# Convolution, attention and mixture of experts on one core: gate rows sent in quarters, a new order, the conv bias moved into the border, and a sigmoid made of exp and ln

### What is the reference?

```python
y = _ln_last(x.transpose(0, 2, 3, 1), ln2d_w, ln2d_b).transpose(0, 3, 1, 2)
y = jnp.einsum('bchw,oc->bohw', y, inproj_w) + inproj_b[None, :, None, None]
y = lax.conv_general_dilated(y, dw2d_w[:, None, :, :], (1, 1), ((1, 1), (1, 1)), ...) + dw2d_b[None, :, None, None]
...
r = r @ ssm_in_w.T + ssm_in_b
a, g = jnp.split(r, 2, axis=-1)
r = a * jax.nn.sigmoid(g)
```

### What was edited?

Four edits, made together.

1. *Broadcast in quarters.* The read of the gate rows is eight DMAs of 128 KB, two for each pair of experts, with a semaphore for each pair; `gated(n)` waits for its own pair's.
2. *Border instead of bias step.* `z_out` writes the product straight into the inside of `zpad`; the border, where the padding must be zero after the bias, is set to minus the bias by two POOL steps (`borders_less_bias`). The bias reaches the result through `conv_b`, the tap sum times the bias plus the convolution's bias, as the addend of the first tap.
3. *Sigmoid from exp and ln.* exp(-ln(1 + exp(-g - b))): three ACT instructions of the table that is loaded already, each waiting for the one before, and no table loads around them.
4. *New order* on ACT, PE, DVE and POOL, and other numbers of `keep_clock`.

```diff
-                for half in range(2):
-                    e0 = half * (E // 2)
+                for e0 in range(0, E, 2):
                     for q in range(2):
-                        rows = gate_mem[h, q * E + e0:q * E + e0 + E // 2, :]
-                        sp.dma_start(wbc[q * C:(q + 1) * C, h, e0:e0 + E // 2, :],
...
+                        rows = gate_mem[h, q * E + e0:q * E + e0 + 2, :]
+                        sp.dma_start(wbc[q * C:(q + 1) * C, h, e0:e0 + 2, :],
...
+                            .then_inc(Q[f"wbc_in{e0 // 2}"][h], 16)
+            def borders_less_bias():
+
+                pool.wait_ge(S["in_b_ok"], 1)
+                pool.wait_ge(S["zeros_ok"], 1)
+                for edge in (zpad[:, :, 0:H + 2:H + 1, :], zpad[:, :, 1:H + 1, 0:W + 2:W + 1]):
+                    nc.gpsimd.tensor_scalar(edge, edge, in_b[:, 0:1], -1.0, ALU.add, ALU.mult).then_inc(S["border_ok"], 1)
...
-                act.wait_ge(S["ssm_b_ok"], 2)
-                nc.scalar.activation(gate_s[:, h, q, :], (psA, psB)[q][:, h, L:2 * L], ACT.Sigmoid, bias=ssm_b[:, 1:2])\
+                act.wait_ge(S["ssm_nb_ok"], 1)
+                nc.scalar.activation(gate_s[:, h, q, :], (psA, psB)[q][:, h, L:2 * L], ACT.Exp, bias=ssm_nb[:, :],
+                                     scale=-1.0).then_inc(S["expg_ok"], 1)
+                act.wait_ge(S["expg_ok"], 2 * h + q + 1)
+                nc.scalar.activation(gate_s[:, h, q, :], gate_s[:, h, q, :], ACT.Ln, bias=1.0).then_inc(S["lng_ok"], 1)
+                act.wait_ge(S["lng_ok"], 2 * h + q + 1)
+                nc.scalar.activation(gate_s[:, h, q, :], gate_s[:, h, q, :], ACT.Exp, scale=-1.0)\
                     .then_inc(S["sig_ok"], 1)
...
-            nc.scalar.preload_act_table_set("sigmoid_and_others")
-            gate_high()
             ssm_gate(0, 0)
             ssm_gate(0, 1)
+            w1_high(0)
             ssm_gate(1, 0)
             ssm_gate(1, 1)
-            nc.scalar.preload_act_table_set("natural_log_exp_and_others")
...
             hidden_gelu(19)
+            gate_tanh(1)
             hidden_gelu(20)
...
             hidden_gelu(23)
-            gate_tanh(1)
...
             def convolution(h):
 
                 pe.wait_ge(S["z_ok"], h + 1)
+                pe.wait_ge(S["border_ok"], 2)
...
-            keep_clock(7, psB[:, 0, :])
+            keep_clock(4, psB[:, 0, :])
...
             hidden(12)
             hidden(13)
+            hidden(14)
             output(8)
...
             output(13)
-            hidden(14)
             hidden(15)
...
-                nc.vector.tensor_tensor(z_n[:, h, :], psM[:, h, 0:L], rstd[:, h, :], ALU.mult).then_inc(S["zn_ok"], 1)
-                dve.wait_ge(S["zn_ok"], h + 1)
                 dve.wait_ge(S["zeros_ok"], 1)
+                nc.vector.tensor_tensor(zpad[:, h, 1:H + 1, 1:W + 1], psM[:, h, 0:L].rearrange("p (y x) -> p y x", x=W),
+                                        rstd[:, h, :].rearrange("p (y x) -> p y x", x=W), ALU.mult)\
+                                            .then_inc(S["z_ok"], 1)
...
-                nc.vector.tensor_scalar(y, z, w, cols(V_CONV_B), ALU.mult, ALU.add).then_inc(Q["taps"][h], 1)
+                dve.wait_ge(S["border_ok"], 2)
+                dve.wait_ge(S["convb_ok"], 1)
+                nc.vector.tensor_scalar(y, z, w, conv_b[:, :], ALU.mult, ALU.add).then_inc(Q["taps"][h], 1)
...
-                dve.wait_ge(Q[f"wbc_in{e // (E // 2)}"][h], 32)
+                dve.wait_ge(Q[f"wbc_in{e // 2}"][h], 32)
```

More of the change, by code:

```diff
@@ L209, in conv_attention_moe @@
             rows_ok""".split()
-        pair_names = "x_in cen_ps sq_ok var_ps t_lnv t_rstd c_norm t2T_ps t2_stats t2_mv t2_rstd t2_norm taps gate_chain rows_out wbc_in0 wbc_in1".split()
+        pair_names = "x_in cen_ps sq_ok var_ps t_lnv t_rstd c_norm t2T_ps t2_stats t2_mv t2_rstd t2_norm taps gate_chain rows_out wbc_in0 wbc_in1 wbc_in2 wbc_in3".split()
         S = {n: sem(n) for n in names + once_per_pair}
@@ L367, in _ @@
             bad_dirs(0, 1)
+            share_of_rows()
+            mask_of_heads()
+            bad_dirs(1, 0)
             wrap_columns(1)
-            ones_beside_values()
-            bad_dirs(1, 0)
-            small_constants()
             bad_out(0)
             bad_dirs(1, 1)
+            ones_everywhere()
+            bad_out(1)
             attention_residual(0)
-            bad_out(1)
+            ones_beside_values()
+            small_constants()
+            token_rsqrt(0)
             attention_residual(1)
-            token_rsqrt(0)
             token_rsqrt(1)
@@ L562, in _ @@
             squares(0, 1)
+            query_out(0)
+            head_rstd(0)
+            w1_high(1)
             center_squares(2, 1)
-            head_rstd(0)
             rsqrt(2, 1, LN_EPS_TOKEN)
             nc.scalar.preload_act_table_set("gelu_and_others")
-            query_out(0)
-            w1_high(2)
-            w1_high(3)
+            gate_high()
             squares(1, 0)
@@ L867, in _ @@
             column(1)
+            keep_clock(2, psB[:, 0, :])
             centered(2, 0, x1)
-            keep_clock(5, psT[:, 1, :])
+            query_transpose()
+            keep_clock(2, psB[:, 0, :])
             variance(2, 0)
             outproj(1)
-            keep_clock(1, psT[:, 1, :])
+            keys_values(0)
             query_product(0)
-            keys_values(0)
-            keep_clock(2, psT[:, 1, :])
+            keep_clock(9, psT[:, 0, :])
             centered(2, 1, x1)
-            keep_clock(2, psM[:, 1, :])
+            head_products(0)
             variance(2, 1)
-            keep_clock(5, psM[:, 1, :])
-            head_products(0)
+            keep_clock(4, psB[:, 0, :])
+            retrieval(0)
             keys_values(1)
-            retrieval(0)
+            projection(0)
             query_product(1)
-            projection(0)
-            keep_clock(4, psB[:, 0, :])
+            keep_clock(3, psB[:, 0, :])
             t2_to_tokens(0)
-            keep_clock(8, psB[:, 0, :])
+            keep_clock(10, psB[:, 0, :])
             head_products(1)
@@ L892, in _ @@
             hidden(0)
+            logits(0)
+            projection(1)
             hidden(1)
-            projection(1)
             hidden(2)
-            logits(0)
+            t2_to_tokens(1)
             hidden(3)
             hidden(4)
-            t2_to_tokens(1)
             output(0)
@@ L940, in z_out, with conv_bias @@
                 dve.wait_ge(Q["t_rstd"][h], 1)
[L941 to L942 removed]
                 dve.wait_ge(S["zeros_ok"], 1)
+                nc.vector.tensor_tensor(zpad[:, h, 1:H + 1, 1:W + 1], psM[:, h, 0:L].rearrange("p (y x) -> p y x", x=W),
+                                        rstd[:, h, :].rearrange("p (y x) -> p y x", x=W), ALU.mult)\
+                                            .then_inc(S["z_ok"], 1)
+            def conv_bias():
+                dve.wait_ge(S["early_in"], 16)
+                nc.vector.tensor_reduce(tap_sum[:, :], cols(V_CONV, 9), AX.X, ALU.add).then_inc(S["tapsum_ok"], 1)
+                dve.wait_ge(S["tapsum_ok"], 1)
                 dve.wait_ge(S["in_b_ok"], 1)
[L945 to L946 removed]
+                nc.vector.scalar_tensor_tensor(out=conv_b[:, :], in0=tap_sum[:, :], scalar=in_b[:, 0:1],
+                                               in1=cols(V_CONV_B), op0=ALU.mult, op1=ALU.add).then_inc(S["convb_ok"], 1)
             def normalise(n, h, dst):
@@ L1250, in _ @@
             centering()
+            conv_bias()
             z_out(0)
@@ L1262, in _ @@
             conv_sum(1)
+            normalise(1, 0, norm_c)
             weight_sums()
-            normalise(1, 0, norm_c)
             normalise(1, 1, norm_c)
+            gated_u(0, 0)
             kv_weights()
-            gated_u(0, 0)
             gated_u(0, 1)
+            kv_bias_parts()
             gated_u(1, 0)
-            gate_low()
-            ln_weights()
+            w1_low(0)
             gated_u(1, 1)
-            kv_bias_parts()
             clean_dirs(0, 0)
@@ L1278, in _ @@
             clean_dirs(1, 1)
-            w1_low(0)
             normalise(2, 0, xa_c)
-            residual(1)
+            ln_weights()
             square_sums(0, 0)
             square_sums(0, 1)
+            residual(1)
             kv_scaled(0, 0)
             kv_scaled(0, 1)
+            head_matrix(0)
             normalise(2, 1, xa_c)
-            head_matrix(0)
+            with_query_input(0)
             w1_low(1)
-            with_query_input(0)
             square_sums(1, 0)
@@ L1292, in _ @@
             tokens_after_attention(0)
+            gate_low()
             stats(0)
@@ L1300, in _ @@
             w1_low(2)
-            w1_low(3)
             tokens_after_attention(1)
+            stats(1)
             largest(0)
@@ L1305, in _ @@
             gate_parts(0)
-            stats(1)
+            w1_low(3)
             normalised_copies(1)
```

62 lines of the change are left out of this document (31 added, 31 removed).

### What did one profiled run look like?

The page is one execution under the profiler, slowest core; times in us unless marked ns, Lnnn a source line. Parts: engine busy times, 40 slices in busy tenths (PEclk is TensorE's granted clock), DMA queues, the critical chain, the costliest instruction groups (busy, mean ns, idle before and its releaser), DMA issues.

```text
span 93.7 us, 1430 instructions
## 1 busy us (share of the span) xinstructions
PE 82.7 (88%) x438; PEld 53.4 (57%) x438; DVE 54.6 (58%) x168; ACT 54.6 (58%) x112; POOL 23.1 (25%) x48
## 2 busy tenths in 40 slices
PE   3999999989999999898879999998998979919950
PEld 1488874676674355464426588665885646606620
DVE  4007973599967495449569927836245756046270
ACT  4279517999445545599595399706991649000810
POOL 6546000012154205011041000050001805509700
PEclk9999999999999999999999999999999999999999
DMA  1999400000000000000000000000188000891001
GB/s 33 233 364 417 185 0 0 0 7 0 3 0 3 0 0 0 0 0 0 0 0 7 0 0 0 0 0 0 26 238 194 7 0 7 234 213 59 1 0 56
DMA packets 2008, 5.36 MB, mean 57 GB/s; under 512 B 305, under 2 KB 977, under 8 KB 1873
## 3 DMA queue, kind: packets, MB, share of 16 engines
q1 hardware_dynamic: 1856, 5.19, 18.0%
q10 hardware_dynamic: 144, 0.09, 0.4%
HBM read 4.98 MB, written 0.29 MB: 56 GB/s over the span
## 4 chain that ended last, share of the span: by engine, by line
PE 42%; DVE 15%; issue 12%; DMA 12%; ACT 11%; POOL 4%; SPq 1%; DVEq 0%; POOLq 0%; ACTq 0%
DMA wbc<-gate_mem 9%; PE psA L684 5%; PE psM L829 4%; PE psB L621 4%; ACT hs L517 4%; DMA gate_mem<-gate_rows_sb 3%; DVE norm_d L982 3%; POOL rstd L343 2%; DVE prod L1221 2%; PE psA L707 2%; PE psT L632 2%; PE psA L813 2%; PE psB L716 2%; PE psB L720 2%; PE psA L709 2%
## 5 line engine op out<-in xcount | busy, mean ns | idle before, releaser
L517 ACT ACTIVATE hs<-psA,early 128x512 f32<-128x512 f32 x16 | 11.1, 692 | 16.6 <-PE psA L814 13.9
L829 PE MATMUL psM<-hs,w_sb 128*64 128x256 f32 x128 | 14.9, 383 | 2.4 <-DVE prod L1221 2.4
L829 PEld LDWEIGHTS psM<-hs,w_sb 128*64 128x64 f32 x128 | 8.7, 137 | 8.1 <-DVE prod L1221 3.6
L1221 DVE SCALAR_TENSOR_TENSOR prod<-psM,early,wbc 128x256 f32<-128x256 f32 x16 | 6.8, 474 | 8.7 <-DMA wbc<-gate_mem 5.5
L517 ACT ACTIVATE hs<-psB,early 128x512 f32<-128x512 f32 x16 | 11.1, 693 | 0.0
L621 PE MATMUL psB<-warm 128*128 128x512 bf16 x26 | 7.9, 447 | 1.5 <-DVE warm L935 1.5
L356 POOL TENSOR_TENSOR acc<-acc,prod 128x512 f32<-128x512 f32 x5 | 6.4, 1278 | 4.3 <-DVE prod L1221 3.8
L813 PE MATMUL psA<-xh,w_hl 128*128 128x512 f32 x16 | 7.1, 446 | 0.1
L814 PE MATMUL psB<-xl,w_hl 128*128 128x512 f32 x16 | 6.3, 396 | 0.0
L814 PE MATMUL psA<-xl,w_hl 128*128 128x512 f32 x16 | 6.3, 395 | 0.0
L813 PE MATMUL psB<-xh,w_hl 128*128 128x512 f32 x16 | 6.3, 395 | 0.0
(11 more groups left out here) (209 smaller groups left out, 186.4 us busy)
## 6 DMA issues: line engine op xcount, KB each, us to landing
wbc<-gate_mem SPq DMA_DIRECT2D x8, 256.0 KB, 4.4
w_nat<-in_w_dram SPq DMA_DIRECT2D x1, 1024.0 KB, 7.7
late<-in_late_dram SPq DMA_DIRECT2D x1, 616.0 KB, 5.6
w_sb<-in_w_dram SPq DMA_DIRECT2D x1, 512.0 KB, 8.5
ssm_in<-in_ssm_dram SPq DMA_DIRECT2D x1, 320.0 KB, 4.1
x_sb<-in_x_chan_dram SPq DMA_DIRECT2D x2, 128.0 KB, 2.4
out_dram<-fin SPq DMA_DIRECT2D x2, 128.0 KB, 1.7
early<-in_early_dram ACTq DMA_DIRECT2D x1, 89.5 KB, 2.7
```

The lines of the kernel that those rows point to most:

```text
L517: nc.scalar.activation(hs[:, n % RING, :], hidden_bank(n), ACT.Gelu, bias=cols(V_B1 + n % (E * CK))).then_inc(S["h_ok"], 1)
L829: m = nc.tensor.matmul(psM[q * C:(q + 1) * C, bank, c0:c0 + L], w2_sb[:, s % (E * CK), :], hs[:, s % RING, q * L:(q + 1) * L], start=(k == ...
L1221: nc.vector.scalar_tensor_tensor(out=prod[:, n % 4, :], in0=psM[:, bank, c0:c0 + L], scalar=cols(V_B2 + e), in1=wbc[:, h, e, :], op0=ALU.a ...
```

### What were the times without the change?

| what | us |
|---|---|
| median of 3 runs (lowest to highest) | 96.08 (96.04 to 97.79) |
| the profiled execution's own time | 95.4 |
| its span, first to last instruction | 93.7 |
| PE, DVE, ACT, POOL busy in it | 82.7, 54.6, 54.6, 23.1 |

### Did it help?

The kernel now needs 3.9% less time.

The changed kernel takes 92.16 us (median of four runs, 92.14 to 92.42) beside 96.06 us of the kernel before: a ratio of 0.9612 with an interval of 0.9579 to 0.9646, so 3.9 us faster. Forecast were 93.4 us and a range of 91.6 to 95.7. The profiled execution took 92.17 us with a span of 90.4 (before 95.4 and 93.7). Over all its executions the kernel before took 94.93 to 98.57 us; those above 97 show, where it was recorded, a mean granted clock of 0.977 to 0.980 and don't enter the ratios.

The account below looks back on a forecast made before the run. TensorE, busy 88%, was taken as the bound, with its waits on the gate broadcast to remove. Front +1.26, middle -0.6, tail -3.35 gave -2.7 from 96.08, so 93.4 us, range 91.6 to 95.7.

Parts of the forecast that it names:

- carry to the median: Runs' median lay 0.7 above the profiled execution in the kernel before; the same was added for the changed kernel.
- borders: Front: first convolution waits for two new POOL steps behind the ssm_out weights, starting at 9.45 instead of 8.58: +0.87.
- middle: Raster to first hidden matmul: new order of steps saves time, -0.6, with bounds -1.0 to +0.3.
- tail: From first hidden matmul on: quarters and new order remove TensorE's three waits of 3.0 us in all; term -3.35.
- front: sigmoid exchange: First gate: without the table load, Exp waits for the products the load had covered; +0.39 beyond the border shift.
- (a): Tail: late second gates and quarters landing 0.5 later keep 1.3 of the 3.0 waiting: 94.7, chance 0.20.
- (b): Tail: each of 16 broadcast pieces lands 1.1 after the last, so the kernel gets slower: 98.0, chance 0.08.
- (c): Front: with three fewer warm-ups and 1.4 idle, the convolution runs slow, costing 4.2: 97.6, chance 0.06.

Follow-up runs that it names:

- experiment 3: Changed kernel with the sigmoid from its own table and two table loads again: 91.75 us, ratio 0.959.
- experiment 6: Changed kernel's orders alone, with broadcast in halves, table sigmoid and bias step as in the kernel before: 93.24 us, ratio 0.972.
- experiment 8: Changed kernel with border steps ahead of the ssm_out weights on POOL and the sigmoid from its table: 91.27 us, ratio 0.950.
- experiment 10: Changed kernel with border steps first on POOL, table sigmoid and seven warm-up matmuls instead of four: 91.00 us, ratio 0.951.
- experiment 1: Changed kernel with the broadcast in halves again (four DMAs of 256 KB per half of the tokens): 94.21 us, ratio 0.987.
- experiment 7: Changed kernel with the two border steps moved ahead of the ssm_out weights on POOL: 91.26 us, ratio 0.951.
- experiment 4: Changed kernel with the bias step again and no POOL border steps: 92.25 us, ratio 0.962.
- experiment 12: Kernel before with four warm-up matmuls instead of seven: 97.28 us, no ratio.

### Why was the prediction right, and where its sizes were off?

The forecast chose the right mechanism in each part; its sum was 0.6 us short in the span and the carry to the median 0.7. The stated range held, the forecast's own one (92.3 to 94.5) was missed by 0.14: three sizes erred to the same side (borders 0.41, middle 0.42, carry 0.7) and only the tail (0.24) to the other.

| term | forecast | measured in the profile |
|---|---|---|
| front: borders | +0.87 | +0.46 |
| front: sigmoid exchange | +0.39 | +0.39 |
| middle | -0.6 | -1.02 |
| tail | -3.35 | -3.11 |
| span | -2.7 | -3.3 |
| median above the profiled execution | +0.7 | 0.0 |

- **Borders.** The wait for POOL was right, its size not. The ssm weights landed 0.26 earlier than in the profile before, their six steps took 2.52 instead of 2.67, and a border step took 0.33 where I had taken 0.445 from the nearest rows. The mis-sized term is the end of the border steps, 9.45 forecast and 8.94 measured. Over the runs the landing alone moves this end from 8.94 to 9.67, so the term was a range more than a number.
- **Sigmoid exchange.** Right to 0.01, for the reason given: the load that went had covered the products, and Exp waited 0.94 for them. By the Trainium skill's price of a switch (page "ScalarE: Activation LUTs", section "What ACT_TABLE_LOAD costs") the prediction had named a time near 92.0, close to what was measured, but by an accident: the rows of experiments 3, 6, 8 and 10 show no drain.
- **Middle.** The direction was right, the size at the edge of its bounds (-1.0). The mis-sized step is the second half's delay: I had `xa_c(1)` end 23.28 after the raster start and `projection(0)`'s gelu start 2.13 after that; it was 23.12 and 1.93. The rows show it (timeline of 30 to 54, DVE and then PE):

```profile
42.76 0.42 DVE L974 TENSOR_TENSOR xa_c<-psT,rstd 128x256 f32<-128x256 f32 x1
```

```profile
43.50 0.59 PE L760 MATMUL psA<-kv_w,xa_c 128*128 128x256 f32 x2
...
44.48 0.59 PE L794 MATMUL psM<-ret,late 128*128 128x256 f32 x2
...
52.64 0.47 PE L830 MATMUL psA<-xh,w_hl 128*128 128x512 f32 x1
```

  `keys_values(1)` stands in front of `projection(0)` (44.48), but `ret` on DVE ends only at 43.94, so it pushes the projection by 0.5 and not by 1.1. All ten other kernels with this order have 32.5 to 32.7 in this stretch, the three with the old one 33.6: the order, with the numbers of its clock-keeping matmuls, is the cause. Which of its moves makes the 1.0 was not tried.
- **Tail.** Right in its mechanism, 0.24 short. Counted from the first hidden matmul, TensorE came to `output(4)` 0.43 sooner than forecast, and the second half's gate rows came when I had them (22.07 and 22.04); so 0.24 of waiting stayed there. The mis-sized term is the landing: quarter 1 came 3.86 after the first issue, not 3.34 (3.47 to 4.08 over the runs), and that left the 0.32 before outputs 12 and 13. The prediction had the way from the first broadcast through pair 1 and `second(1)` on DVE to the second one; what it did not say, and experiment 1 shows, is that the first broadcast's quarters are worth nearly as much (0.60) as the second's (0.78).
- **The carry to the median.** I added the 0.7 by which the runs' median lay above the profiled execution of before. The changed kernel has no such gap (92.17 profiled, 92.16 median): more than half of the median's error of 1.24.
- **Rivals.** (a) The wait moves: 0.56 of 3.0 stayed, not 1.3. (b) Costs by the piece: the second broadcast's eight pieces landed 0.62 apart (80.04 to 84.41), the issue pitch; falls, except that the last piece of the first broadcast came 4.3 after its issue, where nothing waited. (c) The clock: the convolution ran at full pace from 9.04 (4.56 for its 20 passes), but the suspicion was not idle: TensorE did reach its pace later with four warm-ups (at 6.04 here, at 4.89 in the kernel before), and the wait for the borders hid it here.

### What carries over to other kernels?

When a transfer is cut into pieces, follow every consumer of the first pieces: here the first broadcast's gain went through the vector engine's queue into the second broadcast and nearly doubled the worth of the cut. A new wait should be put first in its engine's queue when its input is early: the two border steps waited 2.2 us behind weights that nobody read for another 12, and one moved line took away the 0.51 for which TensorE had stood. And a table load that lies beside other engines' work may cost less than the instructions that replace it.

### What did the runs show of the hardware that I had not expected?

**TensorE's rise to full pace scatters by microseconds.** The same four matmuls of the first variance, in experiment 6 and in experiment 7 (TensorE's instructions are the same up to there):

```profile
6.21 1.91 PE L650 MATMUL psT<-cen_sq,mean_of 128*128 128x256 f32 x4
```

```profile
5.76 1.03 PE L653 MATMUL psT<-cen_sq,mean_of 128*128 128x256 f32 x4
```

1.91 is the 1.2 GHz level, 1.03 the 2.4 GHz level. With four warm-ups the record of the full level begins anywhere from 5.41 to 9.69 in ten profiles, with seven at 4.49, 4.89, 4.89 and 6.44; TensorE had worked since 1.51 with no pause above 0.3 in all of them. In experiments 4 and 6, whose fronts are the same and whose convolution waits for nothing else, the rise came at 5.67 and 9.69 and the convolution started at 8.43 and 10.24; no other column of the table scatters as much between kernels that are alike there. What sets it stays open.

**The clock fell once, behind a wait of 2.26 us.** In experiment 12 TensorE stood 2.26 before outputs 12 and 13, and then (columns: window, its length, busy time and count of PE, PEld, DVE, ACT, POOL, granted clock, DMA share, GB/s):

```profile
82.70:85.00 2.30, 0.04 (x3) 0.03 (x2) 0.96 (x3) 0.00 (x0) 0.01 (x1) 1.00 0.87 200
85.00:89.00 4.00, 4.00 (x19) 2.28 (x20) 1.90 (x5) 0.00 (x0) 2.55 (x3) 0.58 0.10 35
89.00:92.00 3.00, 3.00 (x21) 2.02 (x21) 0.36 (x1) 2.42 (x4) 1.29 (x1) 0.99 0.00 0
```

The granted clock fell to 0.58 of full over the next four microseconds, that is to the 1.2 GHz level for most of them, and the same 16 matmuls took 3.06 instead of 1.95. The stretch is 1.95 longer than in the profile before, where the wait was 1.97 and the clock held; 0.4 of that is longer waits (2.26 and, before `output(4)`, 0.51 instead of 0.41). The other profiles, with waits up to 1.56 there, show no fall before TensorE's last matmul. That the fall is no accident of one execution is likely: five of the six executions of experiment 12 have a mean clock of 0.979 to 0.982 (0.982 in the profiled one), while in the 54 of the kernels whose profile shows a wait of 1.56 or less none lies below 0.991. The executions of the kernel before with a mean near 0.98 fit this too; their traces were not seen, so that a shorter wait also spares the kernel this loss is argued and not shown.

**A vector step can stand for a whole GpSimd step.** In the second gate chain, on DVE and on POOL:

```profile
72.09 1.07 DVE L1214 TENSOR_TENSOR m<-m 128x4 f32<-128x4 f32 x1
```

```profile
71.88 1.27 POOL L364 TENSOR_TENSOR acc<-acc,prod 128x512 f32<-128x512 f32 x1 [0.24 <-DVE prod L1246]
```

The 4-element sum that takes 0.16 elsewhere ends at 73.16, with POOL's accumulate at 73.15. In experiment 1 it is the next such step that is caught (1.21, ending at 74.48, POOL at 74.43), and in the kernel before the 0.85 step: one step of the second gate chain is caught in each of the fourteen profiles, ends 0.01 to 0.05 after the accumulate, and takes 0.7 to 1.0 us more than elsewhere. The Trainium skill (page "GPSIMD Engine Reference", section "Key points") says that GpSimd shares its memory interfaces with VectorE, and names VectorE instructions with two inputs from SBUF; both steps have two such inputs, and the pair of products at 70.86, with one input from PSUM, takes its usual 0.88 beside POOL's work from 70.56 to 71.63. To move the accumulate out of the chain's way was not tried.
